# A state-space loop with one scan of 640 columns and a new set-up, and the last item of a layer pipeline written out by hand

### What does this kernel compute?

```python
# stage 1: selective state space over (4, 1024, 128), 16 states
x_dbl = einsum('bld,ed->ble', u, W_x)
dt_raw, B_sel, C_sel = x_dbl[..., :64], x_dbl[..., 64:80], x_dbl[..., 80:]
dt = softplus(einsum('blr,dr->bld', dt_raw, W_dt) + b_dt)
A_bar = exp(dt[..., None] * -exp(A_log))
dB_u = (dt * u)[..., None] * B_sel[:, :, None, :]
_, h = associative_scan(_combine, (A_bar, dB_u), axis=1)
y = einsum('bldn,bln->bld', h, C_sel) + u * D_param

# the whole
x = x + layernorm(state_space(layernorm(x)))
x = x + layernorm(experts(layernorm(x)))              # 8 experts, top 2
x = x + layernorm(dynamic_convolution(layernorm(x)))  # 31 taps, 16 heads
x = x + layernorm(six_layers(layernorm(x)))           # local attention and gated FFN, 16 heads
```

### Which lines change?

In the set-up of the state-space stage the two weight matrices of the step are multiplied with each other first, so that one matmul gives the step from the input. The three bf16 parts of B and C are still made, but each part is subtracted in PSUM by a matmul with minus the identity. The first state's product reads PSUM and is made on VectorE alone. In the loop, the decay ahead of the window and the decay in it have tiles of their own in PSUM, and the window of 640 columns is one exponential, one scan and one product across two banks. `eps` is set by memset instead of a load, and `centre` is the second load.

In the layers, the step lists stop earlier, and what they did for the last items is written out for each engine. The last item's exponentials, sums and probabilities go in two halves, its feed-forward part has PSUM banks of its own, and the final normalization is interleaved with it.

```diff
-    in_banks = lambda first: halves(k.banks[:, first * BANK:(first + 2) * BANK])[:, :, 0:HALF]
+    most, few = BANK, MAIN - BANK
+    TAKEN = [(0, 0), (1, 0), (0, 1), (1, 1)]
+
+    def b_bank(n):
+        return 6 if n == 1 else 4
+
+    c_rep = k.banks[:, 3 * BANK - few:4 * BANK]
...
-        def raw_mm(c):
+        def bc_mm(c):
             pe.wait_ge(k.N["n_out"], normed + c + 1)
-            nc.tensor.matmul(bank[4 + c][0:DT_RANK, :], wx_dt[:, :], u_all[:, c * BANK:(c + 1) * BANK], start=True,
-                             stop=True).then_inc(S["a_raw_mm"], 1)
-
-        def bc_mm(c):
             nc.tensor.matmul(bank[6 + c][0:96, :], wx_bc[:, :], u_all[:, c * BANK:(c + 1) * BANK], start=True,
                              stop=True).then_inc(S["a_bc_mm"], 1)
...
-        raw_mm(0)
+        def dt_mm(c):
+            pe.wait_ge(S["a_step"], 1)
+            nc.tensor.matmul(bank[c][:, :], w_step[:, :], u_all[:, c * BANK:(c + 1) * BANK], start=True,
+                             stop=True).then_inc(S["a_dt_mm"], 1)
+
+        def take_off(c, part):
+
+            at, rows = slice(c * BANK, (c + 1) * BANK), slice(32 * part, 64)
+            pe.wait_ge(*((S["a_split"], c + 1) if part else (S["a_hi"], c + 1)))
+            nc.tensor.matmul(bank[6 + c][rows, :], minus[rows, rows], bc3[rows, at], start=False, stop=True,
+                             skip_group_check=True).then_inc(S["a_minus"], 1)
+
+        nc.tensor.matmul(bank[4][:, 0:P], wx_dt[:, :], w_dt[:, :], start=True, stop=True).then_inc(S["a_step_mm"], 1)
         bc_mm(0)
-        raw_mm(1)
         bc_mm(1)
-        for c in range(NCH):
-
-            pe.wait_ge(S["a_raw"], c + 1)
-            nc.tensor.matmul(bank[c][:, :], w_dt[:, :], raw[:, c, :], start=True, stop=True).then_inc(S["a_dt_mm"], 1)
-
-        keep_busy(nc, pe, k.idle, bank[5], 9)
-        pe.wait_ge(k.G["pick_made"], 1)
-        pe.wait_ge(S["a_split"], 4 * NCH)
+        pe.wait_ge(k.G["pick_made"], 2)
+        take_off(0, 0)
+        dt_mm(0)
+        take_off(1, 0)
+        take_off(0, 1)
+        dt_mm(1)
+        take_off(1, 1)
+        keep_busy(nc, pe, k.idle, bank[5], 2)
+        pe.wait_ge(S["a_split"], 2 * NCH)
...
         def y_mm(n):
             if n == 0:
                 pe.wait_ge(k.G["shared_loaded"], 32)
             pe.wait_ge(S["a_hc"], n + 1)
-            for half in range(2):
-                ins = nc.tensor.matmul(bank[2 + half][:, 0:HALF], k.ident[:, :],
-                                       hc[:, n % 2, half * HALF:(half + 1) * HALF], start=(n == 0),
-                                       stop=(n == N_ST - 1))
+            for to, at in ((bank[6], slice(0, most)), (bank[7][:, 0:few], slice(most, MAIN))):
+                ins = nc.tensor.matmul(to, k.ident[:, :], hc[:, n % 2, at], start=(n == 0), stop=(n == N_ST - 1))
             ins.then_inc(S["a_y_mm"], 1)
...
         b_mm(0)
-        keep_busy(nc, pe, k.idle, bank[2], 5)
         b_mm(1)
-        keep_busy(nc, pe, k.idle, bank[2], 4)
...
             if n + 2 < N_ST:
                 b_mm(n + 2)
             if n == 1:
...
-            for half in range(2):
-                at = PRE + half * HALF
-                ins = nc.tensor.matmul(bank[6 + half][:, 0:HALF], pick[:, N_ST + n, :], bc3[:, at:at + HALF],
-                                       start=True, stop=True)
-            ins.then_inc(S["a_c_mm"], 1)
+            for to, at in ((bank[2][:, BANK - few:BANK], slice(PRE, PRE + few)), (bank[3], slice(PRE + few, SLEN))):
+                nc.tensor.matmul(to, pick[:, N_ST + n, :], bc3[:, at], start=True, stop=True).then_inc(S["a_c_mm"], 1)
...
-        act.preload_act_table_set("softplus")
         for c in range(NCH):
-            act.wait_ge(S["a_raw_mm"], c + 1)
-            nc.scalar.activation(raw[:, c, :], bank[4 + c][0:DT_RANK, :], ACT.Copy).then_inc(S["a_raw"], 1)
             act.wait_ge(S["a_bc_mm"], c + 1)
             nc.scalar.activation(bc3[:, c * BANK:(c + 1) * BANK], bank[6 + c][0:96, :],
                                  ACT.Copy).then_inc(S["a_hi"], 1)
-        for to, c, at in ((dt_pre, 0, slice(0, PRE)), (decay[:, PRE:BANK], 0, slice(PRE, BANK)),
-                          (decay[:, BANK:SLEN], 1, slice(0, BANK))):
-            act.wait_ge(S["a_dt_mm"], c + 1)
-            nc.scalar.activation(to[:, :], bank[c][:, at], ACT.Softplus, bias=avec[:, N_ST:N_ST + 1]).then_inc(S["a_dt"], 1)
+        act.preload_act_table_set("softplus")
+        act.wait_ge(S["a_dt_mm"], 1)
+        nc.scalar.activation(dt_pre[:, :], k.banks[:, 0:PRE], ACT.Softplus, bias=avec[:, N_ST:N_ST + 1]).then_inc(S["a_dt"], 1)
+        act.wait_ge(S["a_dt_mm"], 2)
+        nc.scalar.activation(decay[:, PRE:SLEN], k.banks[:, PRE:SLEN], ACT.Softplus,
+                             bias=avec[:, N_ST:N_ST + 1]).then_inc(S["a_dt"], 1)
...
-            for c in range(NCH):
-
-                need(act, S["a_scan"], NCH * (n - 1) + c + 1)
-                nc.scalar.activation(bank[c][:, :], decay[:, c * BANK:(c + 1) * BANK], ACT.Exp,
-                                     scale=a_neg[:, n:n + 1]).then_inc(S["a_abar"], 1)
+            need(act, S["a_sum"], n)
+            need(act, S["a_c_mm"], 2 * n - 1)
+            nc.scalar.activation(bank[2][:, 0:PRE], decay[:, 0:PRE], ACT.Exp, scale=a_neg[:, n:n + 1]).then_inc(S["a_behind"], 1)
             if n == 0:
                 b_keep(1)
+            need(act, S["a_scan"], n)
+            nc.scalar.activation(k.banks[:, 0:MAIN], decay[:, PRE:SLEN], ACT.Exp, scale=a_neg[:, n:n + 1]).then_inc(S["a_abar"], 1)
...
-            ch = Chain(dve, S["a_split"], 4 * c)
-            ch.link(nc.vector.tensor_tensor(rest[:, c, :], bank[6 + c][0:64, :], bc3[0:64, at], ALU.subtract))
-            ch.link(nc.vector.tensor_copy(bc3[0:64, at], rest[:, c, :]))
-            ch.link(nc.vector.tensor_tensor(rest[32:64, c, :], rest[32:64, c, :], bc3[32:64, at], ALU.subtract))
-            nc.vector.tensor_copy(bc3[32:64, at], rest[32:64, c, :]).then_inc(S["a_split"], 1)
+        nc.vector.tensor_scalar(a_neg[:, :], a_neg[:, :], -1.0, None, ALU.mult).then_inc(S["a_exp"], 1)
+        dve.wait_ge(S["a_step_mm"], 1)
+        nc.vector.tensor_copy(w_step[:, :], bank[4][:, 0:P]).then_inc(S["a_step"], 1)
+
+        def lower(c, part):
+
+            at, rows = slice(c * BANK, (c + 1) * BANK), slice(32 * part, 64)
+            dve.wait_ge(S["a_minus"], TAKEN.index((c, part)) + 1)
+            nc.vector.tensor_copy(bc3[rows, at], bank[6 + c][rows, :]).then_inc(S["a_split"], 1)
+
+        for c, part in TAKEN:
+            lower(c, part)
...
-        main, second = slice(PRE, SLEN), slice(BANK, SLEN)
+        dve.wait_ge(S["a_dt"], 2)
+        main = slice(PRE, SLEN)
         nc.vector.tensor_tensor(dtu[:, main], decay[:, main], u_all[:, main], ALU.mult).then_inc(S["a_dtu"], 1)
-        dve.wait_ge(S["a_dtu"], 1)
-        dve.wait_ge(S["a_b"], 1)
-        nc.vector.tensor_tensor(dbu[:, 0, second], dtu[:, second], b_rep[:, 0, second], ALU.mult).then_inc(S["a_dtu"], 1)
+        dve.wait_ge(S["a_dtu"], 2)
+        dve.wait_ge(S["a_b_mm"], 1)
+        nc.vector.tensor_tensor(dbu[:, 0, :], dtu[:, :], k.banks[:, 4 * BANK:6 * BANK], ALU.mult).then_inc(S["a_dtu"], 1)
...
-            nc.vector.scalar_tensor_tensor(out=weighed[:, :], in0=bank[0][:, 0:PRE], scalar=1.0, in1=dbu[:, n % 2, 0:PRE],
+            dve.wait_ge(S["a_behind"], n + 1)
+            dve.wait_ge(*((S["a_dbu"], n) if n else (S["a_dtu"], 3)))
+            nc.vector.scalar_tensor_tensor(out=weighed[:, :], in0=bank[2][:, 0:PRE], scalar=1.0, in1=dbu[:, n % 2, 0:PRE],
...
-        def scan(n, c):
-
-            at = slice(0, BANK - PRE) if c == 0 else slice(BANK - PRE, MAIN)
-            dve.wait_ge(S["a_abar"], NCH * n + c + 1)
-            if c == 0:
-                dve.wait_ge(S["a_sum"], n + 1)
-                need(dve, S["a_hc"], n - 1)
-                start = h_pre[:, n % 2:n % 2 + 1]
-            else:
-                dve.wait_ge(S["a_dtu"], 2)
-                dve.wait_ge(S["a_scan"], NCH * n + c)
-                start = h[:, n % 2, at.start - 1:at.start]
-            nc.vector.tensor_tensor_scan(h[:, n % 2, at], bank[c][:, at.start + PRE - c * BANK:at.stop + PRE - c * BANK],
-                                         dbu[:, n % 2, PRE + at.start:PRE + at.stop], start, ALU.mult,
-                                         ALU.add).then_inc(S["a_scan"], 1)
+        def scan(n):
+
+            dve.wait_ge(S["a_abar"], n + 1)
+            dve.wait_ge(S["a_sum"], n + 1)
+            need(dve, S["a_hc"], n - 1)
+            nc.vector.tensor_tensor_scan(h[:, n % 2, :], k.banks[:, 0:MAIN], dbu[:, n % 2, PRE:SLEN], h_pre[:, n % 2:n % 2 + 1],
+                                         ALU.mult, ALU.add).then_inc(S["a_scan"], 1)
...
-        pool.wait_ge(S["a_split"], 4 * NCH)
         pool.wait_ge(S["a_dt"], 1)
-        first, pre = slice(0, BANK), slice(0, PRE)
```

(240 more changed lines are left out.)

74 lines of the change are left out of this document (38 added, 36 removed).

### What does the profiler show before the change?

How to read it: one execution, slowest core, us unless ns; L and a number is a source line. 1 busy time by engine, 2 the same in 40 slices (tenths; PEclk the granted TensorE clock), 3 DMA queues, 4 the chain that set the end, 5 groups by cost and what they waited for, 6 DMA issues and landing times.

```text
span 773.1 us, 16687 instructions; the slowest of 8 cores (770.9 to 773.1 us)
## 1 busy us (share of the span) xinstructions
PE 727.3 (94%) x5940; PEld 532.3 (69%) x5940; DVE 588.8 (76%) x1059; ACT 618.9 (80%) x1190; POOL 445.2 (58%) x276
## 2 busy tenths in 40 slices
PE   8767999997986999999999999999999999999986
PEld 2334777785754677777777777777777777777864
DVE  3897332588888788888888888888888888888442
ACT  5775847786457798999888998999888988999863
POOL 2775011458888786656666686556656686555410
PEclk9999999999999999999999999999999999999999
DMA  6911100002621010013000310013000100000000
GB/s 182 318 67 50 61 0 2 1 1 75 197 84 35 2 56 1 2 56 92 1 1 14 81 53 1 3 55 92 1 2 26 60 1 1 2 2 1 2 2 18
DMA packets 13975, 32.87 MB, mean 43 GB/s; under 512 B 3340, under 2 KB 5932, under 8 KB 12356
## 3 DMA queue, kind: packets, MB, share of 16 engines
q1 hardware_dynamic: 13892, 31.79, 13.3%
HBM read 27.26 MB, written 4.52 MB: 41 GB/s over the span
## 4 chain that ended last, share of the span: by engine, by line
PE 73%; issue 6%; POOL 6%; DVE 4%; ACT 3%; POOLq 0%; DVEq 0%; ACTq 0%
PE banks L1653 13%; PE banks L1895 13%; PE banks L1805 7%; PE banks L1873 7%; PE banks L1748 6%; PE banks L1956 5%; PE banks L522 4%; PE banks L544 4%; PE banks L1858 3%; POOL tap_acc L867 3%; PE banks L1987 2%; PE banks L1729 1%; PE banks L1926 1%; PE banks L1918 1%; POOL qk_rot L1713 1%
## 5 line engine op out<-in xcount | busy, mean ns | idle before, releaser
L1840 POOL TENSOR_TENSOR prob<-prob,row_inv 128x1024 f32<-128x1024 f32 x30 | 57.1, 1903 | 159.9 <-DVE row_inv L1835 159.9
L1706 POOL TENSOR_TENSOR qk_rot<-qk_rot,rot_b 128x1024 f32<-128x1024 f32 x60 | 142.0, 2367 | 0.1
L1713 POOL TENSOR_TENSOR qk_rot<-qk_rot,rnorm 128x1024 f32<-128x1024 f32 x60 | 114.2, 1904 | 28.6 <-ACT rnorm L1677 28.6
L1895 PEld LDWEIGHTS banks<-y_t,w_vo 128*128 128x128 f32 x960 | 118.0, 191 | 16.0 <-issue 13.3
L1895 PE MATMUL banks<-y_t,w_vo 128*128 128x128 f32 x960 | 127.8, 277 | 0.7 <-ACT y_t L1621 0.5
L1653 PE MATMUL banks<-w_qk,x_a 128*128 128x512 f32 x240 | 122.1, 611 | 1.8 <-DVE rot_b L1700 1.8
L1699 DVE TENSOR_TENSOR qk_rot<-banks,rot 128x512 f32<-128x512 f32 x120 | 83.0, 692 | 23.3 <-ACT qk_sq L1659 22.9
L1659 ACT ACTIVATE qk_sq<-banks 128x512 f32<-128x512 f32 x120 | 71.7, 597 | 23.5 <-PE banks L1653 19.9
L1700 DVE TENSOR_TENSOR rot_b<-banks,rot 128x512 f32<-128x512 f32 x120 | 81.7, 681 | 0.0
L1961 ACT ACT_TABLE_LOAD x60 | 77.0, 1283 | 1.1
L1748 PE MATMUL banks<-ident,qk_rot 128*128 128x128 f32 x480 | 73.8, 278 | 3.8 <-issue 2.0
(11 more groups left out here) (200 smaller groups left out, 1433.9 us busy)
## 6 DMA issues: line engine op xcount, KB each, us to landing
w_qk<-in_w_qk SPq DMA_DIRECT2D x6, 1024.0 KB, 5.1
vo_mem<-vo_out SPq DMA_DIRECT2D x8, 512.0 KB, 4.8
w_vo<-vo_mem SPq DMA_DIRECT2D x4, 1024.0 KB, 4.9
wv_t<-in_wv_t SPq DMA_DIRECT2D x12, 256.0 KB, 3.0
w_o<-in_w_o SPq DMA_DIRECT2D x12, 256.0 KB, 4.0
w_up<-in_w_up SPq DMA_DIRECT2D x1, 2048.0 KB
w_dn<-in_w_dn SPq DMA_DIRECT2D x1, 2048.0 KB
w<-in_w SPq DMA_DIRECT2D x6, 341.0 KB, 3.8
```

Of the source, the lines that this page charges most:

```text
L1706: nc.gpsimd.tensor_tensor(both, both, rot_b[:, side * INNER:(side + 1) * INNER], ALU.add).then_inc(S["rope%d" % side], 1)
L1713: nc.gpsimd.tensor_tensor(heads, heads, rnorm[:, u, side * HEADS:(side + 1) * HEADS].unsqueeze(2).broadcast_to([P, HEADS, DH]), ALU.mult). ...
L1895: ins = nc.tensor.matmul(out_bank(u, 6)[:, 0:BLK], w_vo[:, layer % 2, HP * r + hp, :], y_t[:, i, :], start=(i == 0), stop=(i == HEADS - 1))
```

### What were the times without the change?

| what | value |
|---|---|
| median of 3 runs | 775.18 us (774.45 to 890.12) |
| the profiled execution | 774.86 us |
| its span, slowest core | 773.1 us (all cores 770.9 to 773.1) |
| PE, DVE, ACT, POOL busy | 94%, 76%, 80%, 58% |
| 24 to 70 us (state-space loop) | PE 31.64, DVE 43.81, ACT 34.02, POOL 37.13 of 46.00 us busy |
| 80 to 100 us (experts) | PE 19.17 of 20.00 us busy, granted clock 1.00 |
| 745 to 771 us (drain) | PE 19.88, DVE 7.78, ACT 14.34 of 26.00 us busy |
| table load of ScalarE in the layers (L1961) | 60, mean 1283 ns |
| GpSimd's multiply of the probabilities (L1840) | 30, mean 1903 ns |

### Did it help?

Change in run time: -1.7%.

The changed kernel took 761.21 us and the kernel before 774.82 us beside it (medians of 4 runs each). In one run of each (777.26 and 890.12 us), and in a few of the runs further down, some cores were granted a lower clock and took longer, and every time from here on leaves such runs out: 761.11 us against 774.45 us, 13.3 us less. The ratio is 0.9825, with a 95% interval of 0.9809 to 0.984. The kernel before ran again beside each of the two groups of experiments and took 774.95 and 774.44 us.

What follows compares the result with a forecast made beforehand. State-space stage bound by a ring of VectorE, ScalarE and GpSimd, drain by one item's dependent chain, TensorE waiting in both. 775.2 - 3.7 (set-up) - 4.5 (loop) - 6.5 (drain) = 760.5 us, range 756 to 767.

Steps and rivals of the forecast that it cites:

- Set-up: Start of the state-space stage: earlier `eps`, step weights multiplied beforehand and first product from PSUM keep 3.7 us.
- the first sum: Set-up of the state-space stage: the first weighed sum, at 23.75 us before, was put at 19.2 us.
- what holds the second sum: Set-up: the second product, a 2.35 us GpSimd multiply, holds the second sum back, so 3.7 us are kept.
- Loop: State-space loop: a step, nearly all VectorE's, falls from about 3.0 to about 2.7 us; fifteen steps give 4.5 us.
- The argument on the scan: Loop, VectorE: scans cost 2.1 ns a column and 0.21 us each time; one of 640 columns takes 1.55 us.
- Drain: Last items' dependent chain: shorter by 7.2 us together, of which 6.5 us are taken.
- three reasons: Drain: halves, no 1.28 us table load between attends, and earlier item's down projection behind outputs bring the residual 4 us earlier.
- The values in a bank of their own: Drain, last item: the values in their own PSUM bank save 0.8 us.
- the tail behind the last `x_a`: Drain's end: with two normalization chunks done before, 3.4 us remain of 5.8 us, 2.4 us less.
- queueing: Drain: allowance that takes the gain from 7.2 us down to 6.5 us.
- The stages between: Between the state-space stage and the drain: should only move earlier; no term of their own in the sum.
- The forecast's way to a slower kernel: First 20 us of expert stage: fewer fillers drop TensorE to 1.2 GHz, about 20 us added; slower by over 2%: 0.04.

### Why was the prediction right?

The forecast was 760.5 us, in a range of 756 to 767, with the larger chance on a gain within 2%; the kernel took 761.21 us, 1.75% less than before. The main cause of the gain is that three chains of dependent work, in which TensorE waits, became shorter: the set-up and the loop of the state-space stage, which ends 8.45 us earlier on the slowest core, and the drain, which is 5.92 us shorter. With the old drain put back alone the kernel took 767.57 us. That leaves 7.4 us for the state-space stage and 6.5 us for the drain, 13.9 us together where 13.3 us were measured, and the kernel before itself differed by 0.5 us from one group of runs to the next (774.45, 774.95, 774.44).

**Set-up, forecast 3.7 us.** The second state's weighed sum starts 3.76 us earlier on the slowest core, 3.3 us in the median of the cores, and 2.5 to 4.0 us core by core, so it is partly chance that the one that is timed came so near. The first matmul starts 0.96 us earlier without the wait for `eps` (forecast 0.5; not tried alone). With the product of the two weight matrices undone alone the sum came 2.1 us later, and the kernel took 762.38 and 763.00 us. With the first state's product put back on two engines, from SBUF, the sum came 1.1 us later, and the kernel took 761.86 us. The three overlap in part. One more piece was not in the forecast: VectorE's multiply of the step by the input took 1.56 us before, beside a multiply of GpSimd, and takes 0.80 us now (the rows stand in the last section). One step missed: the first sum was put at 19.2 us and starts at 20.34 us. VectorE has the last part of the split of B and C to write (16.59 to 17.27 us), then a scan of 0.96 us and the products of 0.80 and 1.22 us, one after another; the forecast spoke of the softplus and the last product alone. It cost little: GpSimd's product for the second state, which the forecast had as what holds the second sum, ends at 22.33 us, and the sum starts at 22.48 us. But in the trace the sum follows VectorE's scan of 21.01 us at 1.47 us, the same distance as in the loop, so the two chains end within about 0.1 us of each other, and the forecast named one of them.

**Loop, forecast 4.5 us.** From the second sum to the stage's output 42.69 us pass, where 47.38 us passed: 4.69 us. The step falls from 3.00 to 2.68 us, and the forecast had 2.7. The argument on the scan was sound: VectorE has no idle time in the step, a scan costs about 0.21 us each time it is issued, and one scan of 640 columns takes 1.544 us, where 1.55 was forecast. With the scan alone cut in two again the step was 2.90 us and the kernel took 764.79 us. So the joined scan gives 0.22 us a step, and 0.10 us more comes from the gap between the two pieces, 0.13 us in the kernel before and 0.03 us with the scan cut in the changed one. The forecast's own numbers (0.478 + 1.283 - 1.55 = 0.21 us) take the step only to 2.79 us, 3.2 us for fifteen steps. The 2.7 us had 0.1 us for which it gave no reason, and that the gap filled it is luck. ScalarE and GpSimd still fit, with 0.33 us of idle time a step left on GpSimd. The Trainium skill, DVE: opcode table, instruction layouts, handler registers and perf-mode slots, section 6. Datapath and trigger behaviour, says that the built-in scan runs at half throughput. The trace agrees: 384 more columns cost a scan 0.805 us, 2.1 ns each, while VectorE's product `nout` of the last normalization takes 0.29 us for 128 columns and 0.42 us for 256, 1.0 ns for each more. That a scan is long for its columns does not make cutting it free: each piece brings its fixed cost again.

**Drain, forecast 6.5 us.** It gave 5.9 us, and this is the term with the mis-sized step. The last item's residual was to come 4 us earlier within the drain, for three reasons that the forecast did not size one by one, and came 2.57 us earlier: 1.24 us up to the first attend (the matmul of the probabilities with the values), 0.29 us between the two attends, 1.04 us behind them. The halves of the last probabilities matter: with whole ones the kernel took 763.15 us, and TensorE idled 1.75 us for them. But ScalarE's table load of 1.28 us taken out between the two attends gave 0.29 us. TensorE's next instruction there is the up projection of the item before, which waits for its normalized input until 739.39 us and takes 0.90 us, and only then does the second attend start. In the kernel before the two ended together: the up projection at 749.42 us and ScalarE's copy behind the table load at 749.43 us. A second wait stood right beside the one that was removed. The values in a bank of their own gave 1.0 us (0.8 forecast; not tried alone, but the timelines of the last item part only there, where VectorE waited for the values' matmul until 763.32 us before and now waits for ScalarE's gate), and the tail behind the last `x_a` gave 2.34 us (2.4 forecast). With the three chunks of the normalization after the last item the kernel took 762.89 us, and from the reciprocal of the last item but one to the last `x_a` it was 32.48 us, against 32.47, so the early chunks cost nothing. The 0.7 us that the forecast took off for queueing covered half of the error of 1.4 us in the residual: that is luck too.

**The stages between, forecast unchanged.** They pass the 8.45 us on but for 0.62 us on the slowest core. The forecast's way to a slower kernel was that fewer filler matmuls would let TensorE's clock fall to 1.2 GHz for 20 us in the expert stage. This happened in small: on three cores, 0, 2 and 7, the granted clock was 0.50 from 78 to 80 us and 0.67 to 0.84 in the 2 us behind, where the kernel before had 1.00 on them. They are the three longest of the eight. These are the time slices after, first of core 7, then of core 6 (start and end, length, then the busy time of each engine, and behind POOL the granted clock):

```profile
74.00:76.00 2.00, 1.23 (x15) 0.75 (x12) 1.01 (x3) 1.94 (x6) 0.00 (x0) 1.00 0.24 76
76.00:78.00 2.00, 2.00 (x14) 1.61 (x13) 0.00 (x0) 1.51 (x2) 0.00 (x0) 0.98 0.65 223
78.00:80.00 2.00, 2.00 (x6) 1.58 (x5) 0.00 (x0) 0.84 (x2) 0.00 (x0) 0.50 0.00 0
80.00:82.00 2.00, 2.00 (x7) 1.55 (x7) 0.12 (x1) 0.93 (x3) 0.00 (x0) 0.67 0.00 0
```

```profile
74.00:76.00 2.00, 1.02 (x17) 0.95 (x17) 1.14 (x3) 1.94 (x7) 0.00 (x0) 1.00 0.00 0
76.00:78.00 2.00, 2.00 (x14) 1.47 (x14) 0.00 (x0) 1.81 (x3) 0.00 (x0) 1.00 0.76 250
78.00:80.00 2.00, 1.93 (x9) 1.38 (x9) 0.00 (x0) 1.05 (x3) 0.00 (x0) 1.00 0.03 12
```

Core 7 issued 6 matmuls from 78 to 80 us at 1.2 GHz, core 6 issued 9 at 2.4 GHz. The forecast's 20 us did not come, as the clock rose again within the full stage. Nor is this fall a loss against the kernel before: core 7 has three such falls there too, near 182, 226 and 250 us, and three in the changed kernel, near 79, 175 and 242 us, and its mean granted clock is 0.992 in both. From the stage's output to the reciprocal of the last item but one it takes 655.5 us before and 656.2 us after, and core 6, with no fall in the changed kernel, takes 653.2 us. That the fillers have to do with it is not shown.

### What carries over to other kernels?

Where an engine has no idle time in a loop, count its instructions and not only their columns: the two scans cost 1.761 us and the joined one 1.544 us, and between the pieces there was a gap of 0.13 us, or 0.03 us with fewer waits ahead of the second (that the waits made it is not shown). When two chains meet at one instruction, an experiment that lengthens both does not tell which of them sets its start: with the step's two matmuls put back, the scan still started 0.04 us behind the split of B and C. Write out the last item of a pipeline on its own, where its chain is all that is left; halves, which take VectorE 1.72 us for the sums and reciprocals in place of 1.47 us, pay there (1.7 us). Before a removed wait is counted at its full length, look for the one that ends next: a table load of 1.28 us gave 0.29 us, as the engine that waited had another wait beside it.
